# One graph layer on one Trainium2 core: histogram from batched one-hots, projections moved beside the sort, kinds counted from the sorted keys

## The chip, the core and the metric

The kernel runs on one of the eight cores of a Trainium2 chip (trn2). TensorE (PE) is the matmul engine, VectorE (DVE) the elementwise one, ScalarE (ACT) does activations and copies, GpSimd (POOL) issues the indexed transfers here, SyncE (SP) the plain ones. The time is the device time of one execution in microseconds (us); the metric is its median over runs.

## The reference, cut to what matters

There are 6,250 nodes with 128 features and 200,000 edges, each with a source, a destination and one of three kinds. An edge's message is an attention of its source over its destination's eight heads, plus an embedding of the kind; projected messages are summed by source, added to x and normalised.

```python
Q, K, V = (x @ W.T + b).reshape(-1, 8, 32) for each of the three
scores = einsum('ehd,egd->ehg', Q[src], K[dst]) / sqrt(32)
msg = einsum('ehg,egd->ehd', softmax(scores), V[dst]).reshape(-1, 256)
out_e = (msg + edge_emb[kind]) @ Wo.T + bo
x = layernorm(x + segment_sum(out_e, src, 6250))
```

## The kernel before

The work is in four blocks, one after another; between two blocks all engines meet at a barrier. A node number is 128 * hi + lo, with 49 values of hi.

**Block 1** (L119 to L463) does two things at once. DVE turns source and kind of each edge into 128-wide columns (L405 to L420: 26 turns through PE), and for each of 98 groups of 16 columns builds one-hots in bf16: L433 compares an iota row of 147 (kind and hi together) with a [P, 1] scalar, L432 does the same over 128 values of lo. ACT builds 7 of the 16 lo one-hots in two steps each (L263, L260). PE multiplies each pair into a histogram in PSUM (L325), 1568 matmuls of 147 columns. Each time two groups are done, PE also projects one of 49 node tiles to Q, K and V (L335 for the bias, L336 for the weights), ACT copies it out (L251) and SP stores it (L195, L196). Each edge column has its own scalar, so there is one DVE instruction for each one-hot:

```python
for k in range(GT):                                              # L430
    if k >= ACT_TILES:
        dve.tensor_scalar(oh_lo[:, par, k, :], iota_row[:, 0:P], win[:, par, 0, k:k + 1], None, ALU.is_equal)
    last = dve.tensor_scalar(oh_kh[:, par, k, :], iota_row[:, :], win[:, par, 1, k:k + 1], None, ALU.is_equal)
```

At the end (L445 to L462) the counts of three kinds are added up to the degree of each node, its spare slots (`spare`) and its output row (`node_row`). ACT starts zeroing `sums` and `firsts` in DRAM at once (L242, L244). The counts by kind stay in SBUF for block 4.

**Block 2** (L466 to L695) sorts 262,144 keys. DVE fills the keys (L567 to L589): source << 15, kind << 13, destination, with padding to full blocks of eight slots. Meanwhile POOL zeroes the buffers kv, qd and qg (L519 to L521). The bitonic sort runs on DVE alone (L594, L595: minimum and maximum of 1024 elements each), but for six turns of the whole key array by PE (L530) that DVE and ACT copy back (L637, L552). From the sorted keys DVE then decodes sources and slots (L658, L660) and derives, with three exchanges with PE, the row of each block in its window (L664 to L694).

**Block 3** (L698 to L1056) runs 239 supers of 128 blocks of 8 slots. Each has one indexed gather of Q rows and eight of K/V rows by POOL (L819, L827), scores and values on PE, softmax steps on ACT and DVE, and the spreading of the weights by SP's DMAs (L783). DVE transposes the messages into `mt` (L986) and builds the membership matrix (L989); PE sums blocks of one source (L934), ACT copies the result (L855), SP stores it to `sums` (L770) and its last row to `firsts` (L771). The kv ring has 5 places: POOL waits at L824 for the values five supers back.

**Block 4** (L1059 to L1220) adds `firsts` into `sums`, gathers 49 tiles of 128 rows (L1115), transposes them on PE (L1127), copies (L1160), multiplies by Wo (L1135). DVE adds, for each tile, counts times the three kind rows (L1198, three instructions in a chain of dependence over `xs`), then PE's product (L1205), and normalises in 4 chunks (L1210 to L1220), with squares and roots on ACT.

## Time and profile before

| | us |
|---|---|
| median of 3 runs (4021.16 to 4030.89) | 4024.68 |
| the profiled execution, its own time | 4022.74 |
| its span, first to last instruction | 4020.9 |
| block 1, to the start of block 2 | 0 to 496.5 |
| block 2 | 496.5 to 990.8 |
| block 3 | 990.8 to 3906 |
| block 4 | 3906 to 4020.9 |

| engine | busy us | share of the span |
|---|---|---|
| DVE | 3025.3 | 75% |
| POOL | 2295.4 | 57% |
| PE matmul | 2254.5 | 56% |
| ACT | 2101.2 | 52% |

The share of an engine is a mean over four blocks with different limits, so each block is to be read for itself. PEclk is the granted clock of TensorE: 1.00 is 2.4 GHz, 0.50 is 1.2 GHz, and a value between is a mix of both over the stretch.

### The profile page before, as it was taken

The page shows a single profiled execution, that of the slowest core. Times are in us where ns is not written, and L with a number is a line of the kernel's source. Part 1 is how long each engine was busy: PE and PEld are TensorE (multiplying, and loading weights), DVE is VectorE, ACT ScalarE, POOL GpSimd, SP SyncE. Part 2 cuts the span into 40 slices and gives each one's busy share as a digit, 9 for nine tenths or more (in the row PEclk, how much of TensorE's full clock was granted, in tenths as well). Part 3 has the DMA queues.
Part 4 walks back from the last instruction along what each step waited for, and adds up shares of the span by engine and source line. Part 5 has one row for each costly group of instructions (what it writes and reads, how often), then busy time and mean ns, then how long its engine had stood idle before and what let it go on. Part 6 is the DMA issues. An engine that isn't in the chain of part 4 may idle for free. (4 is left out here: it accounts for less than half of the span.)

```text
span 4020.9 us, 132047 instructions
## 1 busy us (share of the span) xinstructions
PE 2254.5 (56%) x48832; PEld 1923.5 (48%) x48832; DVE 3025.3 (75%) x6579; ACT 2101.2 (52%) x6563; POOL 2295.4 (57%) x2220
## 2 busy tenths in 40 slices
PE   4676600011466666666666666666666666666655
PEld 3444400011465555555556565555555555655544
DVE  7999999987666677676767776667766777677747
ACT  4998700001555556555556555556555556556532
POOL 0000010000777777777777777777777777777735
PEclk9888855555677788777877787778787788888777
DMA  3111100000788888888888888888888888873343
GB/s 112 51 54 50 58 18 0 0 0 27 208 225 227 225 227 226 223 226 225 227 222 224 227 225 225 226 225 227 225 225 224 224 226 228 225 202 62 57 85 98
DMA packets 372941, 652.50 MB, mean 162 GB/s; under 512 B 155209, under 2 KB 222763, under 8 KB 372364
## 3 DMA queue, kind: packets, MB, share of 16 engines
q0 software_dynamic: 167168, 445.03, 41.3%
q1 hardware_dynamic: 198508, 193.43, 17.5%
q8 instruction: 416, 6.82, 0.8%
q10 hardware_dynamic: 6816, 6.95, 0.5%
q14 instruction: 33, 0.27, 0.0%
HBM read 551.72 MB, written 62.43 MB: 153 GB/s over the span
## 5 line engine op out<-in xcount | busy, mean ns | idle before, releaser
L827 POOL DMA_INDIRECT kv<-kv_tab,slot_idx x1912 | 1970.3, 1030 | 586.5 <-issue 556.3
L920 PE MATMUL po<-ad,kv 128*32 128x128 f32 x30592 | 1295.4, 347 | 812.7 <-DMA ad<-at 810.1
L863 ACT ACTIVATE ex<-sx 32x128 f32<-32x128 f32 x3824 | 1174.9, 307 | 1013.4 <-DVE sx L1036 926.3
L920 PEld LDWEIGHTS po<-ad,kv 128*32 128x32 f32 x30592 | 1230.7, 144 | 914.5 <-issue 912.4
L975 DVE STREAM_TRANSPOSE kt<-kv 128x1024 f32<-128x1024 f32 x478 | 588.9, 1232 | 105.8 <-PE ps L904 70.2
L819 POOL DMA_INDIRECT qg<-q_tab,blk_src x239 | 243.8, 1020 | 550.2 <-DMA blk_src<-head_src 477.7
L904 PE MATMUL ps<-kt,qd 128*32 128x64 f32 x15296 | 431.6, 231 | 221.2 <-issue 153.4
L986 DVE STREAM_TRANSPOSE mt<-po 128x256 f32<-128x256 f32 x239 | 106.0, 443 | 571.1 <-PE po L920 537.9
L904 PEld LDWEIGHTS ps<-kt,qd 128*32 128x32 f32 x15296 | 330.2, 115 | 313.1 <-issue 293.8
L848 ACT ACTIVATE qd<-qt 32x256 f32<-32x256 f32 x956 | 395.7, 414 | 97.8 <-DVE qt L968 50.9
L1004 DVE TENSOR_REDUCE den<-ex 128x64 f32<-128x512 f32 x239 | 251.2, 1051 | 183.0 <-ACT ex L863 139.4
L433 DVE TENSOR_SCALAR oh_kh<-iota_row,win 128x147 bf16<-128x147 bf16 x1568 | 348.0, 255 | 3.5
L1031 DVE TENSOR_TENSOR at<-ex,rm 128x512 f32<-128x512 f32 x478 | 306.5, 681 | 15.9 <-DMA ad<-at 14.9
L519 POOL MEMSET kv<- 128x20480 f32 x1 | 17.2, 17159 | 491.7 <-POOLq L119 491.7
L263 ACT ACTIVATE off<-iota_row,win 128x128 bf16<-128x128 bf16 x686 | 257.1, 388 | 72.4 <-DVE win L427 71.4
L530 PE MATMUL turn_ps<-ident,keys 128*128 128x128 f32 x96 | 22.0, 423 | 443.9 <-DVEq L634 443.9
L552 ACT ACTIVATE keys<-turn_ps 128x512 f32<-128x512 f32 x12 | 7.2, 598 | 457.9 <-PE turn_ps L530 457.9
L1023 DVE TENSOR_REDUCE mx<-sx 128x64 f32<-128x512 f32 x239 | 244.4, 1023 | 0.0
L530 PEld LDWEIGHTS turn_ps<-ident,keys 128*128 128x128 f32 x96 | 19.7, 227 | 445.9 <-DVEq L634 445.9
L432 DVE TENSOR_SCALAR oh_lo<-iota_row,win 128x128 bf16<-128x128 bf16 x882 | 218.0, 247 | 0.0
L325 PE MATMUL hist<-oh_kh,oh_lo 128*128 128x147 bf16 x1568 | 139.2, 249 | 137.4 <-DVE oh_kh L433 137.4
L594 DVE TENSOR_TENSOR keys<-keys 128x1024 f32<-128x1024 f32 x161 | 197.2, 1225 | 5.5
(176 smaller groups left out, 2417.0 us busy)
## 6 DMA issues: line engine op xcount, KB each, us to landing
ad<-at SPq DMA_DIRECT2D x1912, 64.0 KB
kv<-kv_tab,slot_idx POOLq DMA_INDIRECT x1912
sums<-summed SPq DMA_DIRECT2D x239, 128.0 KB
kv_tab<-qkv SPq DMA_DIRECT2D x49, 256.0 KB, 2.0
sums<-zero ACTq DMA_DIRECT2D x1, 6528.0 KB, 29.2
q_tab<-qkv SPq DMA_DIRECT2D x49, 128.0 KB, 1.7
qg<-q_tab,blk_src POOLq DMA_INDIRECT x239
firsts<-summed SPq DMA_DIRECT2D x239, 1.0 KB
```

The lines of the kernel that those rows point to most:

```text
L263: act.activation(off[:, k, :], iota_row[:, 0:P], ACT.Square, scale=-1.0, bias=win[:, par, 0, k:k + 1]).then_inc(apart, 1)
L433: last = dve.tensor_scalar(oh_kh[:, par, k, :], iota_row[:, :], win[:, par, 1, k:k + 1], None, ALU.is_equal)
L819: gp.indirect_dma_start(out=qg[:, k % 2, :], out_offset=None, in_=q_tab, in_offset=bass.IndirectOffsetOnAxis(ap=blk_src[:, k:k + 1].bitcas ...
L827: gp.indirect_dma_start(out=kv[:, r, j, :], out_offset=None, in_=kv_tab, in_offset=bass.IndirectOffsetOnAxis(ap=slot_idx[:, k, j:j + 1].bi ...
L848: last = act.activation(qd[r, k % 2, :, H * q:H * q + H], qt[r, :, :], ACT.Copy)
L863: last = act.activation(ex[32 * q:32 * q + 32, k % 2, :, :, :].rearrange("p (f i) g h -> p i f g h", i=BT)[:, x], sx[32 * x:32 * x + 32, k ...
L904: last = pe.matmul(ps[32 * i:32 * i + 32, k % 2, half, :, SLOTS * b:SLOTS * b + SLOTS], qd[:, k % 2, BPT * (BT * half + i) + b, :], kt[:, ...
L920: last = pe.matmul(po[32 * x:32 * x + 32, k % 2, P * half:P * half + P], kv[:, k % RING, j, HD + g * DH:HD + (g + 1) * DH], ad[:, k % 2, : ...
L975: dve.transpose(kt[:, half, :, :, :].rearrange("p i g r -> p i (g r)"), kv[:, k % RING, BT * half:BT * half + BT, 0:HD]).then_inc(k_turned, 1)
L1004: summed_up = tick(dve.tensor_reduce(den[:, :, :], ex[:, was, :, :, :].rearrange("p j g h -> p j h g"), AX.X, ALU.add))
L1023: most = tick(dve.tensor_reduce(mx[:, :, :], sx[:, par, :, :].rearrange("p (f g) c -> p f c g", f=2), AX.X, ALU.max))
L1031: last = dve.tensor_tensor(at[:, odd, :, :, :], ex[:, was, :, :, :], rm[:, odd, :, :].unsqueeze(2).to_broadcast([P, TPS, H, H]), ALU.mult)
```

## The change

**Block 1** keeps only the histogram, without kinds. The sources are loaded as [125, 1600] (`field`, a load that block 2 used to do) and used as they lie; lo and hi become bf16 arrays. For each of 50 groups of 32 edge columns DVE builds all the one-hots with two two-source instructions, with the edge as the innermost dimension: 49 x 32 elements for hi, 128 x 32 for lo. PE takes one edge's column of each, so both operands have a step of 32 bf16 elements (64 bytes). ACT and the node projections are gone from it.

**Block 2** takes over, beside the sort: the turns of the weights, all 49 projections on PE, ACT and SP, and the zeroing of `sums` and `firsts` (ACT's DMAs). kv, qd and qg are zeroed by ACT behind the projections instead of POOL. The key array is filled by one memset with a ready pattern. PE waits for the last projection ahead of the first turn of the keys. After the sort DVE extracts the kinds and compares them with three values (2048 elements each), PE counts them by block in 48 bf16 matmuls, ACT copies the counts to `blk_kinds`.

**Block 3**: one more DVE copy of 128 x 3 for each super puts the counts beside `mt`; the product has 259 columns instead of 256, and rows of `sums` and `firsts` have 272 floats (1088 bytes) instead of 256.

**Block 4**: the kinds' rows are no longer added by DVE. A third transpose (3 columns) and a third accumulating matmul (3 rows deep) on PE and a second small copy on ACT do it. There are 5 chunks instead of 4, the last of 5 tiles.

```diff
-GT = 16
-GROUPS = 2 * (-(-E // (2 * GT * P)))
+GT = 32
+GROUPS = EW // GT
+ROW = HD + 16
...
@@ block 1, DVE @@
+                dve.tensor_copy(iota_wide[:, :, :], iota_row[:, :].unsqueeze(2).to_broadcast([P, P, GT]))
...
+                dve.wait_ge(fields_in, 16)
+                link(dve.tensor_scalar(code[0:EP, :], field[0:EP, 0, :], P - 1, None, ALU.bitwise_and))
+                link(dve.tensor_copy(lo_b[0:EP, :], code[0:EP, :]))
+                link(dve.tensor_scalar(code[0:EP, :], field[0:EP, 0, :], 7, None, ALU.logical_shift_right))
+                link(dve.tensor_copy(hi_b[0:EP, :], code[0:EP, :]))
...
-                    for k in range(GT):
-                        if k >= ACT_TILES:
-                            dve.tensor_scalar(oh_lo[:, par, k, :], iota_row[:, 0:P], win[:, par, 0, k:k + 1], None, ALU.is_equal)
-                        last = dve.tensor_scalar(oh_kh[:, par, k, :], iota_row[:, :], win[:, par, 1, k:k + 1], None, ALU.is_equal)
+                    to = bass.ds(g * GT, GT)
+                    dve.tensor_tensor(oh_hi[0:EP, par, :, :], iota_wide[0:EP, 0:NT, :],
+                                      hi_b[0:EP, to].unsqueeze(1).to_broadcast([EP, NT, GT]), ALU.is_equal)
+                    dve.tensor_tensor(oh_lo[0:EP, par, :, :], iota_wide[0:EP, :, :],
+                                      lo_b[0:EP, to].unsqueeze(1).to_broadcast([EP, P, GT]), ALU.is_equal).then_inc(onehots, 1)
@@ block 1, PE @@
-                        last = pe.matmul(hist[:, 0:KCOLS], oh_lo[:, par, k, :], oh_kh[:, par, k, :],
+                        last = pe.matmul(hist[:, 0:NT], oh_lo[0:EP, par, :, k], oh_hi[0:EP, par, :, k],
                                          start=False, stop=False, skip_group_check=True)
@@ block 2, PE, ahead of the turns of the keys (the projections' code is moved as it was) @@
+                for t in range(4):
+                    tile(t, t % 2)
+                with pe.Fori(2, NT // 2) as i:
+                    for par in range(2):
+                        tile(2 * i + par, par)
+                tile(NT - 1, 0)
+                project(NT - 1, 0)
+                pe.wait_ge(qkv_copied, NT)
@@ block 2, PE, behind them @@
+                pe.wait_ge(kinds_set, 1)
+                for k in range(KINDS):
+                    for h in range(2):
+                        c = 2 * k + h
+                        for j in range(SLOTS):
+                            blocks = of_kind[:, k, :].rearrange("p (h b j) -> p h b j", h=2, j=SLOTS)[:, h, :, j]
+                            last = pe.matmul(kind_ps[:, c // 4, (c % 4) * P:(c % 4 + 1) * P], blocks, ident_bf[:, :],
+                                             start=(j == 0), stop=(j == SLOTS - 1))
@@ block 2, ACT, behind the copies of the projections @@
+                act.activation(kv[:, :, :, :].rearrange("p a b c -> p (a b c)"),
+                               zero_1[:, 0:1].to_broadcast([P, RING * TPS * 2 * HD]), ACT.Copy)
@@ block 2, DVE: filling the keys @@
-                link(dve.memset(key_i, PADKEY))
-                link(dve.tensor_scalar(key_i, key_i, ROW_SHIFT, None, ALU.logical_shift_left))
+                link(dve.memset(keys[:, 0, :], PAD_FLOAT))
...
-                link(dve.tensor_scalar(key_i, key_i, DST_MASK, None, ALU.bitwise_or))
...
-                link(dve.tensor_scalar(key_i, key_i, KEY_BASE, None, ALU.bitwise_or))
@@ block 2, DVE: behind the sort @@
+                for k in range(KINDS):
+                    last = dve.tensor_scalar(of_kind[:, k, :], kind_i[:, :], float(KINDS - k), None, ALU.is_equal)
+                last.then_inc(kinds_set, 1)
@@ block 3 @@
+                        dve.tensor_copy(mt[:, was, HD:].unsqueeze(2),
+                                        blk_kinds[:, :].rearrange("p (k h n) -> p k h n", k=KINDS, h=2)[:, :, c % 2, at_super])
-                    pe.matmul(pb[:, 0:HD], member[:, k % 2, :], mt[:, k % 2, :], start=True, stop=True).then_inc(blocks_summed, 1)
+                    pe.matmul(pb[:, 0:HD + KINDS], member[:, k % 2, :], mt[:, k % 2, :], start=True, stop=True).then_inc(blocks_summed, 1)
@@ block 4 @@
-            CHUNKS = 4
-            edge = [c * NT // CHUNKS for c in range(CHUNKS + 1)]
+            edge = [0, 13, 25, 36, 44, NT]
+            CHUNKS = len(edge) - 1
+                    pe.transpose(pt4[0:KINDS, k, HD:HD + P], ms[:, r, HD:HD + KINDS], ident[:, :]).then_inc(ms_turned, 1)
+                    pe.matmul(py4[:, k, 0:D], kst[:, k, :], kindw[:, :], start=False, stop=True).then_inc(out_done, 1)
+                    act.activation(kst[:, t % 2, :], pt4[0:KINDS, t % 2, HD:HD + P], ACT.Copy).then_inc(mst_copied, 1)
-                            kind_added[t] = tick(dve.scalar_tensor_tensor(xs[:, t, :], kindw[:, k, :], counts[:, k, t:t + 1],
-                                                                          xs[:, t, :], ALU.mult, ALU.add))
```

## Rows read from the trace of the kernel before

**Rows 1.** Windows: us, then busy us (instructions) of each engine, PEclk, DMA share, GB/s.
```profile
10.00:25.00 15.00, 3.62 (x14) 2.92 (x14) 1.38 (x2) 1.28 (x1) 0.00 (x0) 1.00 1.15 360
100.00:480.00 380.00, 260.51 (x1766) 185.30 (x1764) 377.00 (x2319) 341.45 (x1289) 0.00 (x0) 0.89 0.14 52
600.00:900.00 300.00, 10.92 (x48) 9.83 (x48) 286.64 (x249) 3.59 (x6) 0.00 (x0) 0.52 0.00 0
...
1500.00:1600.00 100.00, 62.49 (x1630) 53.98 (x1634) 71.20 (x113) 56.80 (x171) 77.16 (x75) 0.83 0.82 225
```
**Rows 2.** Groups of instructions, by form, block 1: the one-hots on DVE.
```profile
L433 DVE TENSOR_SCALAR oh_kh<-iota_row,win 128x147 bf16<-128x147 bf16 x1568 | 348.0, 255 | 3.5
L432 DVE TENSOR_SCALAR oh_lo<-iota_row,win 128x128 bf16<-128x128 bf16 x882 | 218.0, 247 | 0.0
```
**Rows 3.** Timeline, end of block 1 and start of block 2: start us, us.
```profile
50.64 0.17 DVE L427 COPY win<-lo_c 128x16 f32<-128x16 f32 x1
...
475.72 1.05 PEld L325 LDWEIGHTS hist<-oh_kh,oh_lo 128*128 128x128 bf16 x16 [2.31 <-DVE oh_kh L433]
...
484.58 1.53 PEld L325 LDWEIGHTS hist<-oh_kh,oh_lo 128*128 128x128 bf16 x16 [3.38 <-DVE oh_kh L433]
...
486.45 0.31 DVE L445 COPY counts<-hist 128x147 f32<-128x147 f32 x1 [1.92 <-PE hist L325]
...
496.49 17.16 POOL L519 MEMSET kv<- 128x20480 f32 x1 [491.73 <-POOLq L119]
...
498.78 15.95 DVE L568 TENSOR_SCALAR keys<-keys 128x2048 int32<-128x2048 int32 x1
...
518.91 1.23 DVE L581 TENSOR_SCALAR keys<-keys 128x2048 int32<-128x2048 int32 x1
...
528.40 1.23 DVE L594 TENSOR_TENSOR keys<-keys 128x1024 f32<-128x1024 f32 x1
529.54 1.22 DVE L595 TENSOR_TENSOR keys<-keys 128x1024 f32<-128x1024 f32 x1
```
**Rows 4.** Timeline, the decoding behind the sort and the start of block 3.
```profile
979.08 2.01 DVE L660 TENSOR_SCALAR place<-keys 128x2048 int32<-128x2048 int32 x1
...
987.78 0.42 DVE L687 COPY blk_pos<-turn_ps 128x256 f32<-128x256 f32 x1 [2.22 <-PE turn_ps L543]
...
990.92 13.95 ACT L880 ACTIVATE ad<-zero_c 128x8192 f32<-128x8192 f32 x2 [32.28 <-DVE zero_c L1046]
```
**Rows 5.** Timeline: ACT's DMA issue in block 1, and projections on PE.
```profile
2.67 19.96 ACTq L244 DMA_DIRECT2D firsts<-zero  x1
...
489.28 0.81 PE L336 MATMUL pq<-wt,xt 128*128 128x384 f32 x2
...
489.93 0.81 PE L335 MATMUL pq<-bias,top 128*128 128x384 f32 x2
```
**Rows 6.** The turns of the keys by PE: duration ns min/median/max, first and last start us.
```profile
L530 PE MATMUL turn_ps<-ident,keys x96: 317/421/478, 836.7 to 958.4; 128*128 128x128 f32 x96
```
**Rows 7.** Block 3: POOL's gathers in the stretch 1500 to 3500 us, and over the whole span.
```profile
L827 POOL DMA_INDIRECT kv<-kv_tab,slot_idx x1331 | 1375.2, 1033 | 409.0 <-issue 386.6 <-PE po L920 22.4
...
L827 POOL DMA_INDIRECT kv<-kv_tab,slot_idx x1912: 996/1002/2442, 996.1 to 3866.8; - x192
```
**Rows 8.** Block 4: the kinds' group on DVE, and the timeline of single steps.
```profile
L1198 DVE SCALAR_TENSOR_TENSOR xs<-kindw,counts,xs 128x128 f32<-128x128 f32 x147 | 42.6, 344 | 5.5 <-DMA xs<-in_x_dram 5.5
...
3925.75 1.08 POOL L1115 DMA_INDIRECT ms<-sums,node_row  x1 [3.10 <-DMA sums<-fs,first_row]
...
3931.78 1.06 PE L1135 MATMUL py<-wot,mst 128*128 128x128 f32 x4
...
3932.64 0.64 PE L1127 MATMUL pt<-ident,ms 128*128 128x128 f32 x2
...
3941.97 0.61 PE L1135 MATMUL py<-wot,mst 128*128 128x128 f32 x4
...
4004.28 0.29 DVE L1205 TENSOR_TENSOR xs<-py,xs 128x128 f32<-128x128 f32 x1 [0.48 <-PE py L1135]
```

More of the change, by code:

```diff
@@ new lines, in _, with count @@
+            @block.tensor
+            def _(pe):
+                pe.wait_ge(zero_bf_set, 1)
+                pe.matmul(hist[:, 0:NT], zero_bf[:, :], zero_bf[:, 0:NT], start=True, stop=False, skip_group_check=True)
+                def count(g, par):
+                    pe.wait_ge(onehots, g + 1)
+                    for k in range(GT):
+                        last = pe.matmul(hist[:, 0:NT], oh_lo[0:EP, par, :, k], oh_hi[0:EP, par, :, k],
+                                         start=False, stop=False, skip_group_check=True)
+                    last.then_inc(counted, 1)
+                for par in range(2):
+                    count(par, par)
+                with pe.Fori(1, GROUPS // 2) as i:
+                    for par in range(2):
+                        count(2 * i + par, par)
+                pe.wait_ge(consts, 5)
+                pe.wait_ge(busy_set, 1)
+                pe.matmul(prefix[:, 0, 0:NT], above[:, :], busy[:, :], start=True, stop=True)
+                pe.matmul(prefix[:, 1, 0:NT], ones[:, :], busy[:, :], start=True, stop=True).then_inc(prefixed, 1)
@@ new lines, in _, with turn_x @@
+                pe.wait_ge(emb_in, 16 * KINDS)
+                pe.wait_ge(bias_in, 64)
+                pe.matmul(turn_ps[0:KINDS, 3, 0:D], ones[0:1, 0:KINDS], bo_row[:, :], start=True, stop=False)
+                for c in range(2):
+                    last = pe.matmul(turn_ps[0:KINDS, 3, 0:D], embt[:, c, :], wot[:, c, :], start=False, stop=(c == 1))
+                last.then_inc(kindw_done, 1)
+                pe.wait_ge(wt_copied, 1)
+                pe.wait_ge(kindw_copied, 1)
+                def turn_x(t, par):
+                    pe.wait_ge(x_in[par], 16 * (t // 2 + 1) if isinstance(t, int) else 8 * (t - par) + 16)
+                    if not isinstance(t, int) or t >= 1:
+                        pe.wait_ge(xt_copied, t)
+                    pe.transpose(px[:, 0:P], xin[:, par, :], ident[:, :]).then_inc(x_turned, 1)
@@ new lines, in project @@
+                def project(t, par):
+                    pe.wait_ge(xt_copied, t + 1)
+                    if not isinstance(t, int) or t >= 2:
+                        pe.wait_ge(qkv_copied, t - 1)
+                    for c in range(2):
+                        cols = slice(c * HALF, (c + 1) * HALF)
+                        to = turn_ps[:, 2 * par + c, 0:HALF]
+                        pe.matmul(to, top[:, :], bias[:, cols], start=True, stop=False)
+                        last = pe.matmul(to, xt[:, par, :], wt[:, cols], start=False, stop=True)
+                    last.then_inc(qkv_done, 1)
```

600 lines of the change are left out of this document (249 added, 351 removed).

## The prediction

> **What bounds the kernel now.** I read the windows first, then the groups of block 1, the timeline across the joints of the blocks, the waits of POOL in block 3 and the timeline of block 4. Block 1 is DVE's: in 380 us of it DVE is busy 377 us, with 2319 instructions [rows 1]. These are the one-hots, 882 and 1568 of them [rows 2]: each is short (128 or 147 elements, about 250 ns with overlap), so the count of instructions costs, not the bytes. From the first window copy at 50.6 to the copy of the counts at 486.45 it takes 435.8 us [rows 3]; PE, ACT and the projections lie beside it. Block 2 is DVE's too (286.6 of 300 us [rows 1]), and its start has a stall: a shift of 2048 elements took 15.95 us, where one of the same shape takes 1.23 us; POOL's memset of kv, 17.16 us long, runs at that time [rows 3]. Block 3 is set by POOL's issue of gathers: 1331 in 2000 us are 12.02 us for eight, busy 1375.2 us and 386.6 us of plain issue, while only 22.4 us went to waiting for PE [rows 7]. In block 4 DVE is nearly always busy, 147 of its instructions for the kinds [rows 8].
>
> **1. Start of block 1.** Today 50.6 us pass before the first one-hot, behind turns of columns and loads that share the DMA engines with the zeroing of sums. After: 0.8 MB of sources at the 360 GB/s of the second stretch [rows 1] are 2.2 us, with start and landing about 5; beside it the wide iota, 4096 elements; then four passes over 1600 elements at 1.23 us for 2048 [rows 3], 3.9 us. I take 11 us (bounds 8 and 20): -39.6.
>
> **2. Histogram on DVE.** A group of 32 columns has (49 + 128) x 32 = 5664 elements in two instructions. No row has a two-source instruction in bf16. From above: the two-source f32 step of the sort, 1024 elements in 1.14 us from start to start [rows 3], gives 6.3 us a group and 315 us for 50. From below: one-source in 32 bits, 2048 elements in 1.23 us [rows 3], 0.6 ns an element or 3.4 us a group, less the fixed part of a short instruction, which the long one-hots need only twice; without it 0.55 ns, 3.1 us, 155 us. By element width the second is nearer, as 16-bit operands can hardly be moved more slowly than 32-bit ones; the row of 147 against that of 128 elements, 8 ns for 19 more [rows 2], says so as well. DVE: 155 to 170, upper end 315.
>
> By the Trainium skill, VectorE: DVE Perf Modes, section on the perf-mode tier table, tensor_tensor in bf16 within SBUF runs at two elements a cycle and f32 at one. By that page a group takes 5664 / 2 / 0.96 ns = 2.95 us plus two starts, an estimate of 155 us for the histogram. That sentence is no part of the sum.
>
> **3. Histogram on PE.** 1600 pairs of load and matmul. Today 16 loads stand in 1.05 us at the high clock, 66 ns a pair, and in 1.53 us, 96 ns, where part of it runs at the low one [rows 3]; there the 147 moving columns set the pitch, now 49. 32 x 66 ns = 2.1 us, less than DVE's 3.1: hidden. But both operands now have a step of 64 bytes. The nearest row is DVE's: the placing of slots reads with a large step and takes 2.01 us for 2048 elements against 1.23 us for the same size without [rows 3, 4], a factor of 1.63. 66 x 1.63 = 108 ns gives 3.45 us a group and 172 us; at 96 ns x 1.63 it is 250 us. Between DVE's 160 and PE's 172 I take 165 us, and 2.5 us for PE's last group. So the copy of the counts comes at 11 + 167.5 = 178.5 instead of 486.45.
>
> The Trainium skill speaks against this layout: Advanced Engine Details and Errata, section SBUF Cachelines, says that accesses which hit another 16-byte line each time pay a penalty. Our step is 64 bytes, so every column of weights would pay; on DVE the 2.01 us against 1.23 us agrees. If the page holds for PE in full it is rival A.
>
> **4. From the counts to block 2.** Today 10.0 us (486.45 to 496.49), with a wait for PE behind three projections. After, the prefix products come at once and two additions are gone: 5 us (3 to 8). Block 2 starts at 183.5 instead of 496.5: **-313.**
>
> **5. Keys.** 31.9 us today from 496.5 to the first exchange [rows 3]. POOL's memset goes, so 15.95 us go with the instruction that it held (it isn't needed with the ready pattern), about 1 us of another held one, and two passes of 1.23 us. New: four small memsets and one pass over the pads, 0.9 us. **-18.5**; the first exchange starts at 197.
>
> **6. The sort** takes 450.7 us and stays. What moves beside it: for a tile four products of two records, one product each 0.65 us at the high clock [rows 5], 2.6 us and 0.3 for the turn of x, 2.9 us; 49 tiles 142 us, at the low clock 284. ACT was held 20 us in issuing the zeroing [rows 5] and will be again, ahead of the copies. Then the fills of kv, qd and qg, 23040 elements at 13.95 us for 16384 [rows 4], 20 us. With 6 us for turning weights ACT is free at 183.5 + 6 + 20 + 142 + 20 = 372, at the low clock 514. The first turn of keys comes 308 us behind the first exchange (836.7 - 528.4 [rows 3, 6]), at 505. Cost nothing; cover 133 us; if it were gone, each us of lateness would be one of DVE. SP's q and kv stores have only the projections in their queue, and its first request behind them is the one for the sorted keys. The zeroing of sums also ends far ahead of block 3.
>
> **7. Behind the sort.** DVE: a small copy, four extractions of 512 and three comparisons of 2048, at 1.23 us [rows 3]: 5.3 us, from above at 2.01 [rows 4] 8.6. Then 48 loads and matmuls at 66 to 96 ns, 3.2 to 4.6 us, with a step penalty 7.5; then ACT's two copies, 1 us. Today the same place has a wait of 2.2 us and 2 us of DVE behind it [rows 4], which now run beside PE. **+8.5** (8 to 17).
>
> **8. Block 3.** The copy of 128 x 3 joins 239 supers behind the transpose of mt; the membership matrix, the transpose of q and all of DVE's body queue behind it, PE's sum waits for the matrix, and SP's store for that. DVE has 29 of 100 us free [rows 1], and POOL waits for PE little. 0.1 us of lateness on 1 super in 10 and some rows 6% longer: **+2**, from 0 to rival C.
>
> **9. Block 4.** DVE loses 42.6 us of work [rows 8], 0.87 us a tile, and is no longer the bound. Next are POOL, 1.32 us a gather (1375.2 + 386.6 over 1331 [rows 7]), and PE. At the low clock PE's four records of the product keep it from 3931.78 to 3932.64 [rows 8], 0.86 us, 0.215 a record; with two transposes 1.3 us a tile. At the high clock the four take 0.61 where the others take 1.06 [rows 8], in proportion 0.8 to 0.9 a tile. The third transpose and product are half as much again: 1.95 to 2.05 and 1.3 us. The first tiles run at the low clock as today: 5 x 2.05 + 44 x 1.33 = 69 us, and 4 to 5 where DVE's chunks hold both product buffers: 74, with 3 of landing for the first gather 77, against 78.5 today (3925.75 to the last sum at 4004.28 [rows 8]). ACT's second copy hides behind PE. The tail is some 1 us shorter, as a small last chunk is eaten up by the chunk before it, which now finishes there too. **-3** (-12 to +25, that with a low clock throughout).
>
> **Sum:** -313 - 18.5 + 8.5 + 2 - 3 = -324. Against the profiled execution's own time of 4022.7 that is 3698.7; the median lies 2 us above it, so 3700.
>
> **Rivals.**
>
> *A, the strided operands make PE the bound of block 1.* For it: the factor 1.63 on DVE; against: PE has room, as it is hidden up to 97 ns a pair. At 110 to 156 ns a pair it takes 176 to 250 us; middle 130 ns, 208 us: 3743. Chance 0.17.
>
> *B, DVE runs the bf16 comparisons at the rate of the sort,* because the second source is a repeated row. Histogram 315 us: 3850. Chance 0.09.
>
> *C, slower: the new copy locks POOL out in block 3.* Place: DVE's copy in SBUF against POOL's gathers, the same sharing that stretched the shift of 1.23 us to 15.95. The longest gather is 2442 ns against 996 [rows 7], so the dearest collision costs 1.45 us; one in each super is 346 us, giving 4044. It decides from 1.36 us a super on (324 / 239). Against: today's copies cost on average 37 ns a gather, and this one has 3 elements. Chance 0.02.
>
> *D, the projections do not hide beside the sort.* Only at the low clock throughout (+9), or if the chain from load to turn to copy to store keeps today's 8.9 us a tile (435.8 / 49): ready at 665 instead of 505, +160, 3860. Against: each step is double-buffered, and PE did four tiles without a gap once the one-hots had ended. Chance 0.03.
>
> **How the numbers follow.** The forecast case has 0.69 and its own range 3685 to 3722. About 0.2% (8 us) is what a measurement of this kernel can tell from no change. Low end: histogram at 155 and block 4 at its best, 3680. High end: takes in A with 250 us, 3790; left out are B, C and D with 0.14, and a little below. Faster 0.97 (all but C and a rest), same 0.01, slower 0.02.
>
> **What would show it.** Right: first group at about 11 us, two instructions a group, together 3.1 us; pairs on PE under 97 ns; first exchange near 197; ACT's fill ended ahead of 400; the first turn of keys without a wait on projections; 12.0 us a super; no DVE row for kinds in block 4, POOL and PE near 1.3 us a tile. Wrong: a comparison of 4096 elements that takes over 3 us (B), DVE waiting for the count (A), gathers with a mean over 1.1 us (C), a wait of DVE at the first turn (D).

## The result, and the profile after

The kernel takes 3776.9 us (median of 4 runs, 3771.5 to 3782.2) against 4024.6: a ratio of 0.9383, 95% interval 0.9364 to 0.9401. The forecast was 3700, its range 3680 to 3790: the time is inside it, and 77 us above the forecast. The profiled execution took 3774.8 us, 76.1 more than the sum of the forecast (3698.7). The joints between the blocks show where they are:

| us in the profile | before | after | moved by | forecast |
|---|---|---|---|---|
| block 2 starts | 496.5 | 188.9 | -307.6 | -313 |
| first exchange of the sort | 528.4 | 202.1 | -326.3 | -331.5 |
| block 3 starts | 990.8 | 671.3 | -319.5 | -323 |
| block 3's length | 2915.3 | 2948.2 | +32.9 | +2 |
| block 4's length | 114.8 | 153.6 | +38.8 | -3 |

So blocks 1 and 2 together came within 4 us of the forecast (-319.5 against -323), and blocks 3 and 4, which were priced at nearly nothing, gave 72 us back.

**Blocks 1 and 2.** The timeline of the first one-hots and of two groups in the middle; beside [rows 2], where a one-hot was an instruction of its own, two instructions now make those of 32 columns:

```profile
9.29 0.99 DVE L229 TENSOR_SCALAR code<-field 125x1600 int32<-125x1600 int32 x1 [4.33 <-DMA field<-in_src_dram]
13.50 0.98 DVE L241 TENSOR_TENSOR oh_hi<-iota_wide,hi_b 125x1568 bf16<-125x1568 bf16 x1
...
104.26 0.98 DVE L241 TENSOR_TENSOR oh_hi<-iota_wide,hi_b 125x1568 bf16<-125x1568 bf16 x1 [0.38 <-PE hist L194]
105.16 2.28 DVE L243 TENSOR_TENSOR oh_lo<-iota_wide,lo_b 125x4096 bf16<-125x4096 bf16 x1
107.39 0.98 DVE L241 TENSOR_TENSOR oh_hi<-iota_wide,hi_b 125x1568 bf16<-125x1568 bf16 x1
107.49 6.27 PEld L194 LDWEIGHTS hist<-oh_hi,oh_lo 125*128 125x128 bf16 x64 [0.45 <-DVE oh_lo L243]
...
185.03 0.21 DVE L252 COPY whole<-hist 128x49 f32<-128x49 f32 x1 [3.41 <-PE hist L194]
```

The two engines tie: 64 loads (two groups) in 6.27 us are 98 ns a pair and 3.14 us a group. DVE's two instructions, 0.98 and 2.28 us long, overlap a little and take 3.13 us from start to start (104.26 to 107.39). Each waits about 0.4 us for the other once in two groups. Over the whole histogram that makes 3.43 us a group ((185.03 - 13.50) / 50), PE's last group included. The projections hid as forecast: ACT's fills ended at 365.6, and the first turn of the keys came at 510.7, released by DVE and not by a projection:

```profile
364.94 0.61 ACT L491 ACTIVATE qg<-zero 128x512 f32<-128x512 f32 x1
...
510.68 1.73 PE L420 MATMUL turn_ps<-ident,keys 128*128 128x128 f32 x7 [165.44 <-DVEq L587]
```

**Block 3.** POOL's gathers in the stretch 1500 to 3500 us, for [rows 7]: the Q rows before, then K/V and Q rows after:

```profile
L819 POOL DMA_INDIRECT qg<-q_tab,blk_src x166 | 167.0, 1006 | 50.6 <-issue 43.3 <-PE po L920 7.3
...
L792 POOL DMA_INDIRECT kv<-kv_tab,slot_idx x1316 | 1357.6, 1032 | 419.2 <-issue 383.3 <-PE po L885 36.0
L784 POOL DMA_INDIRECT qg<-q_tab,blk_src x165 | 173.7, 1053 | 50.3 <-issue 46.0 <-PE po L885 4.3
```

A gather of K/V rows is as long as before (1032 ns against 1033), but there are 15 fewer in the same 2000 us, some 20 us of gathers at 1.32 us each. POOL waited 36.0 us instead of 22.4 for PE's values to free a buffer, and the gathers of Q rows were busy 6.7 us longer (1053 ns each against 1006).

**Block 4.** Windows of before (in the first two rows the clock rises, in the last two it has fallen again) and of after, the columns as in [rows 1]:

```profile
3925.00:3935.00 10.00, 5.70 (x25) 5.05 (x26) 2.95 (x12) 1.81 (x5) 7.14 (x7) 0.50 0.27 80
3945.00:3955.00 10.00, 5.98 (x40) 4.42 (x39) 9.67 (x28) 3.93 (x8) 7.87 (x8) 1.00 0.27 82
...
3965.00:3975.00 10.00, 6.88 (x36) 6.35 (x36) 9.84 (x28) 3.38 (x7) 6.44 (x7) 0.66 0.50 146
...
3985.00:3995.00 10.00, 7.31 (x37) 6.55 (x35) 9.73 (x28) 3.51 (x7) 5.24 (x6) 0.55 0.41 124
```

```profile
3640.00:3650.00 10.00, 7.89 (x30) 6.02 (x30) 0.58 (x2) 2.12 (x8) 6.52 (x7) 0.50 0.35 98
3650.00:3750.00 100.00, 100.00 (x376) 77.88 (x376) 33.26 (x62) 28.00 (x90) 42.93 (x42) 0.50 0.26 74
```

Before, PE was busy 57 to 73% of these windows, and its granted clock rose to 1.00 (2.4 GHz) some 30 us into the block. It did not stay there: with nothing but full-size instructions it fell to 0.66 and 0.55 in two later windows. After, PE's records cover 100.00 of 100.00 us, and it stays at 0.50 (1.2 GHz) throughout. One tile in the timeline, with the first gather of the block and the last sum of DVE around it:

```profile
3638.72 1.07 POOL L1085 DMA_INDIRECT ms<-sums,node_row  x1 [3.14 <-DMA sums<-fs,first_row]
...
3662.27 0.69 PE L1097 MATMUL pt<-ident,ms 128*128 128x128 f32 x2
3662.75 0.42 PE L1098 MATMUL pt<-ident,ms 128*3 128x128 f32 x1
3662.96 1.06 PE L1105 MATMUL py<-wot,mst 128*128 128x128 f32 x4
3663.95 0.79 PE L1106 MATMUL py<-kindw,kst 3*128 3x128 f32 x2
3663.97 1.00 POOL L1085 DMA_INDIRECT ms<-sums,node_row  x1 [1.41 <-PE pt L1098]
3664.68 0.69 PE L1097 MATMUL pt<-ident,ms 128*128 128x128 f32 x2
...
3760.52 0.29 DVE L1163 TENSOR_TENSOR xs<-py,xs 128x128 f32<-128x128 f32 x1 [1.58 <-PE py L1106]
```

A tile takes 2.41 us (3662.27 to 3664.68) of PE alone; the gathers (POOL) now wait for PE's transposes, 1.41 us each. From the first gather to the last sum it is 121.8 us, where it was 78.5.

### The profile page after: what moved, and what is told of

It reads as the page before. It is cut to its first block and busy times, and to the rows that moved or that the text cites. A ratio compares the mean times of both kernels' runs of the same rounds, so it can differ in the third digit from the quotient of the medians.

```text
span 3773.0 us, 127757 instructions
## 1 busy us (share of the span) xinstructions
PE 2337.1 (62%) x49027; PEld 2006.6 (53%) x49027; DVE 2711.7 (72%) x4077; ACT 1790.2 (47%) x5251; POOL 2284.6 (61%) x2218
## 3 DMA queue, kind: packets, MB, share of 16 engines
q8 instruction: 425, 6.96, 0.8%
## 5 line engine op out<-in xcount | busy, mean ns | idle before, releaser
L792 POOL DMA_INDIRECT kv<-kv_tab,slot_idx x1912 | 1972.4, 1032 | 607.9 <-issue 553.8
L869 PE MATMUL ps<-kt,qd 128*32 128x64 f32 x15296 | 442.0, 231 | 247.8 <-issue 157.9
L784 POOL DMA_INDIRECT qg<-q_tab,blk_src x239 | 252.0, 1054 | 558.4 <-DMA blk_src<-head_src 485.9
L813 ACT ACTIVATE qd<-qt 32x256 f32<-32x256 f32 x956 | 395.8, 414 | 108.1 <-DVE qt L933 67.1
L547 DVE TENSOR_TENSOR keys<-keys 128x1024 f32<-128x1024 f32 x161 | 197.3, 1225 | 5.5
L548 DVE TENSOR_TENSOR keys<-keys 128x1024 f32<-128x1024 f32 x161 | 196.3, 1219 | 0.0
L899 PE MATMUL pb<-mt,member 128*128 128x259 f32 x478 | 174.2, 448 | 22.3 <-issue 5.2
L983 DVE STREAM_TRANSPOSE sx<-ps 128x512 f32<-128x512 f32 x239 | 157.1, 657 | 27.9 <-PE ps L869 25.2
L194 PE MATMUL hist<-oh_hi,oh_lo 125*128 125x49 bf16 x1600 | 163.1, 278 | 20.6 <-DVE oh_lo L243 20.2
L194 PEld LDWEIGHTS hist<-oh_hi,oh_lo 125*128 125x128 bf16 x1600 | 156.3, 150 | 27.3 <-DVE oh_lo L243 26.9
L820 ACT ACTIVATE summed<-pb 128x259 f32<-128x259 f32 x239 | 92.3, 386 | 158.7 <-PE pb L899 153.5
L1004 DVE TENSOR_TENSOR sx<-sx,mx 128x512 f32<-128x512 f32 x239 | 163.3, 683 | 0.0
```

Of the source, the lines that this page charges most:

```text
L194: last = pe.matmul(hist[:, 0:NT], oh_lo[0:EP, par, :, k], oh_hi[0:EP, par, :, k], start=False, stop=False, skip_group_check=True)
L547: tick(dve.tensor_tensor(to_lo, lo, hi, ALU.min))
L784: gp.indirect_dma_start(out=qg[:, k % 2, :], out_offset=None, in_=q_tab, in_offset=bass.IndirectOffsetOnAxis(ap=blk_src[:, k:k + 1].bitcas ...
L792: gp.indirect_dma_start(out=kv[:, r, j, :], out_offset=None, in_=kv_tab, in_offset=bass.IndirectOffsetOnAxis(ap=slot_idx[:, k, j:j + 1].bi ...
L813: last = act.activation(qd[r, k % 2, :, H * q:H * q + H], qt[r, :, :], ACT.Copy)
L869: last = pe.matmul(ps[32 * i:32 * i + 32, k % 2, half, :, SLOTS * b:SLOTS * b + SLOTS], qd[:, k % 2, BPT * (BT * half + i) + b, :], kt[:, ...
```

## The experiments

Each starts from the kernel after the change. Lengths of blocks 3 and 4 are read from one profiled execution each, from the first load of block 3 to the load of the first rows of windows, and from there to the end.

### Block 4: what holds the clock

**Without the product of the counts.**

```diff
-                        pe.matmul(py4[:, k, 0:D], mst[:, k, c * P:(c + 1) * P], wot[:, c, :], start=(c == 0), stop=False)
-                    pe.matmul(py4[:, k, 0:D], kst[:, k, :], kindw[:, :], start=False, stop=True).then_inc(out_done, 1)
+                        last = pe.matmul(py4[:, k, 0:D], mst[:, k, c * P:(c + 1) * P], wot[:, c, :], start=(c == 0), stop=(c == 1))
+                    last.then_inc(out_done, 1)
```

> Leaves out the product of the kind counts in block 4 (three rows, one a tile), so that the kinds' term is missing from the output; the three-column transpose and its copy stay. Block 4 took 153.6 us after the change and 114.8 before it, with the granted clock at 0.50 from 3650 to 3750 us. Theory 1 (instructions that fill only a corner of TensorE hold its clock down, and the product is the one): the granted clock rises to 1.0 within block 4, and the block takes 110 to 120 us. Theory 1b (the transpose is the one): the clock stays at 0.50, five of six instructions a tile are left, 49 x 0.40 = 20 us less, about 134 us. Rival (the clock was low on entry and stays so, whatever is issued): 134 us too, and the transpose left out instead gives the same.

**Without the three-column transpose.**

```diff
-                    pe.transpose(pt4[0:KINDS, k, HD:HD + P], ms[:, r, HD:HD + KINDS], ident[:, :]).then_inc(ms_turned, 1)
+                    last.then_inc(ms_turned, 1)
...
-                    act.activation(kst[:, t % 2, :], pt4[0:KINDS, t % 2, HD:HD + P], ACT.Copy).then_inc(mst_copied, 1)
...
+                dve.memset(kst[:, :, :], 0.0).then_inc(kst_set, 1)
```

> Leaves out the transpose of the three columns of counts and their copy in block 4; the three-row product stays and multiplies zeros, so that the kinds' term is missing from the output. Theory 1 (the product is what holds the clock): the clock stays at 0.50, five instructions a tile, about 134 us. Theory 1b (the transpose is): the clock rises, 110 to 120 us. If both or neither hold it, this kernel and the one without the product come out alike: 134 us each if either alone is enough to hold it down, 110 to 120 each if it takes both.

**Both of full size.**

```diff
-ROW = HD + 16
+ROW = HD + 32
...
-                    pe.transpose(pt4[0:KINDS, k, HD:HD + P], ms[:, r, HD:HD + KINDS], ident[:, :]).then_inc(ms_turned, 1)
+                    pe.transpose(pt4[:, k, HD:HD + P], ms[:, r, ROW - P:ROW], ident[:, :]).then_inc(ms_turned, 1)
...
-            kst = sb("kst", [KINDS, 2, P], FP32, c4)
+            kst = sb("kst", [P, 2, P], FP32, c4)
...
-                act.activation(kindw[:, :], turn_ps[0:KINDS, 3, 0:D], ACT.Copy).then_inc(kindw_copied, 1)
+                act.activation(kindw[96:96 + KINDS, :], turn_ps[0:KINDS, 3, 0:D], ACT.Copy).then_inc(kindw_copied, 1)
```

> The same result by the same number of instructions, each of full size: the last 128 columns of a row (now of 288 numbers) are transposed, with the three counts at the end of them, and the product runs over 128 rows, of which all but three meet zero weights. Theory 1 and 1b (small instructions hold the clock down): the granted clock rises to 1.0 as it did before the change, and block 4 takes 112 to 122 us, some 35 us less than the 153.6 after the change, although TensorE does no less. Rival (six instructions a tile instead of four are simply too much, or the clock is low on entry): 153 to 156 us with the clock at 0.50.

**A busy start of the block.**

```diff
+                for n in range(48):
+                    pe.matmul(py4[:, 1, 0:D], ident[:, :], wot[:, n % 2, :], start=True, stop=True)
                 pe.wait_ge(firsts_in, 16)
```

> The kernel after the change, with 48 products of full size (results unused) put at the start of block 4, while TensorE would wait for the first gather. Theory 1: the clock may rise during them but falls back to 0.50 once the tiles with their two small instructions run, block 4 150 to 156 us. Rival (the clock is low on entry and can't rise once the tiles run with their short gaps): it is high from the first tile and stays, about 115 to 120 us.

Each of the four kernels was run once. Measured, with the same window of 50 us (3660 to 3710) from three of the traces, in the order no product, no transpose, both of full size:

| | whole | block 4 | granted clock |
|---|---|---|---|
| after the change | 3774.8 | 153.6 | 0.50 |
| no product | 3731.6 | 108.1 | 0.86 |
| no transpose | 3774.0 | 143.6 | 0.50 |
| both full size | 3739.7 | 107.6 | 0.97 |
| busy start | 3790.5 | 160.3 | 0.50 |

```profile
3660.00:3710.00 50.00, 36.18 (x230) 29.79 (x228) 27.79 (x50) 22.67 (x72) 39.13 (x34) 0.86 0.44 123
```

```profile
3660.00:3710.00 50.00, 50.00 (x184) 39.58 (x183) 16.25 (x32) 11.54 (x26) 24.45 (x23) 0.50 0.28 79
```

```profile
3660.00:3710.00 50.00, 40.16 (x306) 35.89 (x304) 27.11 (x49) 23.26 (x75) 38.80 (x36) 0.97 0.46 130
```

In the two with the high clock block 4 took some 108 us, a little under the 110 to 122 that were expected. Theory 1 holds, and it is the product: without it the clock rises, without the transpose it does not (143.6 us, five instructions a tile at 1.2 GHz; 134 was expected). The third row decides against "simply too much work": as many instructions as after the change, each larger, run 46 us faster, since 306 records pass in 50 us, where after the change 376 took 100. PE was less busy there (40.16 of 50 us) and had the high clock; with the three-row product it was busy all the time and had the low one. The busy start was no clean test, and its block took 160.3 us, outside the 150 to 156 of theory 1, as the added products held up the sums that the first gather needs. The window 3630 to 3640 shows the clock at 0.78 and the next at 0.91, but then PE waited 14 us for the first gather and the tiles began at 0.50 again; that they stayed there fits theory 1, but it would also fit a rival that needs a high clock on entry. The full-size pair refutes that rival by itself, since it too began at 0.50.

The Trainium skill says in TensorE: Matmul & The Clock Gate, Part 1 on the clock gate, that the gate sets the clock by how busy the array has lately been. By that, an engine whose records cover 100.00 of 100.00 us would have the high clock; here it had the low one, and the measurement decides.

### Block 3: where 33 us went

Four profiled runs with an unchanged block 3 (the kernel itself and three of those above) took 2948.2, 2950.9, 2956.7 and 2957.5 us, the one with rows of 288 numbers 2958.5. The two experiments on block 1 further down took 2954.9 and 2961.9. So the cost is nearer 40 than 33, with some 10 us of spread. Before was profiled once, 2915.3.

**Without the copy of the counts.** The columns of `mt` are zeroed once instead:

```diff
-                        dve.tensor_copy(mt[:, was, HD:].unsqueeze(2),
-                                        blk_kinds[:, :].rearrange("p (k h n) -> p k h n", k=KINDS, h=2)[:, :, c % 2, at_super])
```

> Leaves out the copy of the three counts into the sums' operand in block 3 (one VectorE operation a super; the three columns are set to zero once), so the kinds' term is missing from the output; the rows keep their 272 numbers and the product its 259 columns. Block 3 took 2948 us (profiled) after the change, 2915 before it, and in three profiled runs of variants with the same block 3 it took 2950 to 2958. Theory 2 (the copy on VectorE's chain lets VectorE fall behind now and then, so that GpSimd waits longer for buffers): block 3 comes back to 2913 to 2922 us, the whole to about 3742 us. Rival (the wider product and the wider rows written, or mere order of events from the earlier start): block 3 stays within 5 us of 2950, the whole near 3777 us.

**Counts summed by PE.** The copy goes as well, and behind the product of 256 columns stands

```diff
+                    pe.matmul(pb[:, HD:HD + KINDS], member[:, k % 2, :],
+                              blk_kinds[:, :].rearrange("p (k h n) -> p k h n", k=KINDS, h=2)[:, :, k % 2, at_super],
+                              start=True, stop=True).then_inc(blocks_summed, 1)
```

> The same result, with the counts summed by a second small product a super on TensorE (128 rows, three columns, straight from the table of counts) in place of the copy on VectorE. Theory 2 (it is VectorE's chain that the copy burdens): block 3 2913 to 2930 us, the whole 3742 to 3760. Rival (any more work between the values and the sums costs as much, or the cost is of the wider rows): 2945 to 2965 us, the whole 3775 to 3795. If small products also hold TensorE's clock down here, the granted clock of block 3 falls under its 0.7 to 0.8 and the block takes over 2990 us.

The first took 3784.3 us (3780.3 to 3787.5), block 3 2954.6; the second 3790.9 (3785.7 to 3791.3), block 3 2963.1. Theory 2 falls: the copy costs nothing that can be seen, and moving it to PE costs a little. A gather of K/V rows took 1029 ns on average in both (1500 to 3500 us), against 1032 after the change, so nothing speaks for a collision with POOL. The second run also says something on block 4. Its granted clock in block 3 was as after the change (second row: counts summed by PE), so a product of three columns doesn't hold the clock down when it has 128 rows:

```profile
1000.00:3500.00 2500.00, 1624.56 (x39962) 1419.57 (x39962) 1759.85 (x2965) 1428.57 (x4312) 1912.25 (x1847) 0.79 0.79 211
```

```profile
1000.00:3500.00 2500.00, 1632.21 (x40062) 1487.71 (x40055) 1730.96 (x2740) 1422.78 (x4293) 1885.00 (x1835) 0.78 0.79 211
```

**Rows as before,** no kinds in blocks 3 and 4:

```diff
-ROW = HD + 16
+ROW = HD
...
-                    pe.matmul(pb[:, 0:HD + KINDS], member[:, k % 2, :], mt[:, k % 2, :], start=True, stop=True).then_inc(blocks_summed, 1)
+                    pe.matmul(pb[:, 0:HD], member[:, k % 2, :], mt[:, k % 2, :], start=True, stop=True).then_inc(blocks_summed, 1)
```

> Leaves the kinds out of blocks 3 and 4 altogether: rows of 256 numbers, no copy, a product of 256 columns, four instructions a tile in block 4; blocks 1 and 2, the order of the keys with them, stay as after the change. Six profiled runs with the block 3 of the change took 2948 to 2962 us for it, one of before 2915. Theory 2b (what lengthens block 3 is the wider rows, their stores and product): 2912 to 2925 us. Rival theory 4 (the order of the keys: within a node the kind now comes ahead of the destination, and the padding slots now come first instead of last, so that the gathers fetch other rows in other slots): 2948 to 2962 us stays. In either case block 4 takes 105 to 115 us, and the whole 3695 to 3710 by theory 2b, 3730 to 3745 by theory 4.

**Keys in the order of before.**

```diff
-ROW_SHIFT, KIND_SHIFT = 15, 13
+ROW_SHIFT, DST_SHIFT, KIND_SHIFT = 15, 2, 0
...
+                link(dve.tensor_scalar(field[0:EP, 2, :], field[0:EP, 2, :], DST_SHIFT, None, ALU.logical_shift_left))
                 link(dve.tensor_tensor(low[0:EP, :], low[0:EP, :], field[0:EP, 2, :], ALU.bitwise_or))
```

> The same result and the same instructions, but for one more shift on VectorE: the kind goes into the two lowest bits of the key, below the destination, so that within a node the edges are sorted by destination and the padding slots come last, as before the change. Theory 4 (order of the keys): block 3 2912 to 2925 us, the whole 3740 to 3750. Rival theory 2b (wider rows) or the place of the buffers in memory: 2948 to 2962 us, the whole 3777 to 3787, the shift's 1.7 us among it.

Block 3 took 2943.2 us with the old rows (whole 3731.6, of which the profiled run was the fastest at 3721.8), and 2953.6 with the old order (3780.6, 3775.2 to 3788.3). Neither theory explains it. 2943.2 lies between what theory 2b and its rival expected, so the wider rows may cost some us, within the spread; but with not a trace of the change left in the body of block 3, it is still some 28 us longer than before.

What was left was what stands ahead of the block. The timeline of PE at the top of its loop, which comes back every ten supers, before and after (start and length, and in brackets the idle time ahead and what ended it):

```profile
1502.03 1.86 PE L904 MATMUL ps<-kt,qd 128*32 128x64 f32 x64 [5.19 <-issue]
1503.08 1.25 DVE L975 STREAM_TRANSPOSE kt<-kv 128x1024 f32<-128x1024 f32 x1 [2.87 <-PE ps L904]
1505.17 0.38 ACT L855 ACTIVATE summed<-pb 128x256 f32<-128x256 f32 x1 [4.42 <-PE pb L934]
```

```profile
1432.31 1.50 PE L869 MATMUL ps<-kt,qd 128*32 128x64 f32 x44 [6.59 <-issue]
1433.45 1.25 DVE L940 STREAM_TRANSPOSE kt<-kv 128x1024 f32<-128x1024 f32 x1 [3.93 <-PE ps L869]
1435.27 0.86 PE L869 MATMUL ps<-kt,qd 128*32 128x64 f32 x20 [1.47 <-issue]
1436.25 0.72 DVE L983 STREAM_TRANSPOSE sx<-ps 128x512 f32<-128x512 f32 x1 [1.13 <-PE ps L869]
1437.42 0.39 ACT L820 ACTIVATE summed<-pb 128x259 f32<-128x259 f32 x1 [7.36 <-PE pb L899]
```

After its jump back PE has nothing to execute for 4 to 6.6 us, in both kernels ("issue": it waits for nothing that the profile shows). Before, the 64 products of the first scores then come in one burst. After, 44 come, and then a second wait, on which DVE's transpose of the scores hangs. This second wait comes at 21 turns of the loop from 940 to 3376 us, 1.0 to 2.7 us each, 36 us together. The queue of instructions in the page of the profile has the size of what is fetched:

```profile
q8 instruction: 425, 6.96, 0.8%
```

6.96 MB in 425 packets are 16.4 KB each. The Trainium skill, Advanced Engine Details and Errata, section ISA Cache, has a line of 16 KB and counts 256 instructions to it. The size agrees; that it is 256 instructions no run here shows by itself. If PE waits where such a piece ends, the place of the loop within a piece decides which work is cut in two, and it depends on how many instructions stand ahead (theory 5). One kernel already spoke for it: with the counts summed by PE, seven small products more stand ahead of the loop. A product is a load and a product for each of two passes, so these are 28 instructions, or 14 records with their loads. There the burst was of 31 and 33 instead of 44 and 20, that is, cut 13 records earlier.

**Moving the end of the piece,** together with the cure for block 4:

```diff
                 pe.wait_ge(qkv_copied, NT)
+                for n in range(28):
+                    pe.matmul(px[:, 0:8], top[:, :], bias[:, 0:8], start=True, stop=True)
```

> The same result; the full-size transpose and product in block 4, and 28 small products with unused results on TensorE between the projections and the first turn of the sort, where it idles: 112 instructions more ahead of the loop of block 3 (a load and a product for each of two passes). Theory 5 (every ten supers TensorE jumps back to the top of its loop and waits for its instructions; they come in pieces of 16.4 KB, 256 instructions of 64 bytes, and after the change the first piece ends inside the scores of the first super, after 44 of 64 products, with a second wait of 1.5 to 1.9 us): now some 240 instructions are left in the first piece, the scores come in one burst of 64 with one wait of 5 to 6 us before it, and block 3 takes 2912 to 2932 us, the whole 3695 to 3715. Rival (the two waits cost nothing beyond what one costs, and the place of the buffers or the earlier work is the reason): one wait in the trace, but block 3 2948 to 2962, the whole 3730 to 3745. A second rival (the pieces are not counted so): the burst of 44 and 20 stays. Block 4 in every case 105 to 112 us.

**The same with 53 products,** and with only the product of block 4 widened:

```diff
+                for n in range(53):
+                    pe.matmul(px[:, 0:8], top[:, :], bias[:, 0:8], start=True, stop=True)
...
-            kst = sb("kst", [KINDS, 2, P], FP32, c4)
+            kst = sb("kst", [P, 2, P], FP32, c4)
...
-                    act.activation(kst[:, t % 2, :], pt4[0:KINDS, t % 2, HD:HD + P], ACT.Copy).then_inc(mst_copied, 1)
+                    act.activation(kst[0:KINDS, t % 2, :], pt4[0:KINDS, t % 2, HD:HD + P], ACT.Copy).then_inc(mst_copied, 1)
```

> The same result; in block 4 the three-column transpose stays and only the product is of full size (128 rows, all but three zero), and 53 small products, 212 instructions, stand ahead of the loop of block 3, which puts the end of the first piece some 142 instructions into the loop, right behind the scores of the first super, as it was before the change. Theory 5: block 3 2912 to 2932 us, like the other kernel of this pair; the rival: 2948 to 2962. Block 4: if the product's few rows alone held the clock down, 105 to 115 us at a clock near 1.0, and the whole 3695 to 3718 by theory 5 (3730 to 3748 by its rival); if the two small instructions share it, 130 us and more.

| | where PE's second wait falls | POOL waits for PE's values | block 3 | whole, median |
|---|---|---|---|---|
| before | none seen | 28.7 us | 2915.3 | 4024.6 |
| after | in the scores | 49.8 | 2948.2 | 3776.9 |
| 53 products | in the sums' product, right behind the scores | 58.5 | 2938.8 | 3720.0 (3709.6 to 3727.4) |
| 28 products | none ahead of the values | 20.7 | 2918.8 | 3698.8 (3692.9 to 3705.2) |

POOL's column covers 2600 us of each and counts the gathers of K/V rows. The two timelines, 28 products first:

```profile
1303.23 1.93 PE L874 MATMUL ps<-kt,qd 128*32 128x64 f32 x64 [5.68 <-issue]
1305.09 1.23 PE L904 MATMUL pb<-mt,member 128*128 128x259 f32 x2
```

```profile
1308.33 1.93 PE L874 MATMUL ps<-kt,qd 128*32 128x64 f32 x64 [6.63 <-issue]
1311.42 1.02 PE L904 MATMUL pb<-mt,member 128*128 128x259 f32 x2 [1.16 <-issue]
```

Theory 5 holds with 28 products: the wait inside the scores is gone and block 3 is within 4 us of before, although it does all that the change added. The clean pair is this kernel and the one with both of full size, which differ in the 28 products alone: block 3 2918.8 against 2958.5, the whole 3698.8 against 3739.7. POOL's wait for PE's values fell from 61.7 to 20.7 us in that pair, by 41.0, as much as the block got shorter (39.7). With 53, the second wait stands at the product of the sums, and the length (2938.8) lies outside what either theory expected, between the two cases: a second wait there costs about half, in one kernel. Two things stay open. POOL's wait was longest there (58.5 us), although the block was shorter than after the change; and the 53 were chosen to put the end where it was taken to be before, but before no second wait is seen, so where its piece ended isn't known. The run also settles block 4: 107.5 us at 0.92 with the small transpose kept, so the three-row product alone held the clock down.

The kernel with 28 products has a ratio to before of 0.9185 (0.9168 to 0.9202), that with 53 of 0.9235 (0.9213 to 0.9257). Both beat both kernels, and the first is 78 us below the change as made.

### Block 1: what a step of 64 bytes costs

**One-hots laid out edge by edge.**

```diff
-            oh_lo = sb("oh_lo", [P, 2, P, GT], BF16, c1)
+            oh_lo = sb("oh_lo", [P, 2, GT, P], BF16, c1)
...
-                                      lo_b[0:EP, to].unsqueeze(1).to_broadcast([EP, P, GT]), ALU.is_equal).then_inc(onehots, 1)
+                                      lo_b[0:EP, to].unsqueeze(2).to_broadcast([EP, GT, P]), ALU.is_equal).then_inc(onehots, 1)
```

> The one-hots of a group of 32 are laid out edge by edge, so that each product reads 128 and 49 columns that lie side by side instead of 64 bytes apart; VectorE then broadcasts the key along the innermost dimension. In the kernel after the change a pair of load and product takes 98 ns (64 in 6.3 us), a group of VectorE 3.27 us. Theory 3 (the step of 64 bytes is what makes the pair 98 ns): within a burst 32 pairs take 2.1 to 2.5 us (66 to 78 ns a pair). Rival (a load of 128 columns and its product take 98 ns however they lie): 3.1 us a burst. VectorE's group: 3.3 us if its doubled rate needs only 16-bit operands, about 5.9 us (177 columns x 32 at 1.04 ns) if it needs the innermost step of each operand, the histogram then 295 to 305 us instead of 171.5.

**Loads and streams exchanged.**

```diff
-                        last = pe.matmul(hist[:, 0:NT], oh_lo[0:EP, par, :, k], oh_hi[0:EP, par, :, k],
+                        last = pe.matmul(hist[0:NT, 0:P], oh_hi[0:EP, par, :, k], oh_lo[0:EP, par, :, k],
```

> The same result, with the 49 high one-hots loaded as weights and the 128 low ones streamed, and the counts turned once at the end; the step of 64 bytes stays. Theory 3 (the strided read is paid for in both operands alike, 177 columns a pair): a pair stays at 95 to 101 ns and the histogram at 171 to 174 us. Rival (the load of 128 strided columns is the slow part and the stream is not): a pair takes 75 to 90 ns, PE waits for VectorE after each group, and the histogram takes 165 to 168 us, 50 groups at VectorE's own 3.27. Second rival (a streamed column with a step costs more than a loaded one): over 110 ns a pair, 180 us and more.

The timeline of the first, then of the second:

```profile
25.94 1.78 DVE L241 TENSOR_TENSOR oh_hi<-iota_wide,hi_b 125x1568 bf16<-125x1568 bf16 x1
26.08 1.52 PE L194 MATMUL hist<-oh_hi,oh_lo 125*128 125x49 bf16 x32 [4.52 <-DVE oh_lo L243]
27.65 4.42 DVE L243 TENSOR_TENSOR oh_lo<-iota_wide,lo_b 125x4096 bf16<-125x4096 bf16 x1
```

```profile
24.65 0.98 DVE L245 TENSOR_TENSOR oh_hi<-iota_wide,hi_b 125x1568 bf16<-125x1568 bf16 x1 [4.29 <-PE hist L196]
31.71 0.97 DVE L245 TENSOR_TENSOR oh_hi<-iota_wide,hi_b 125x1568 bf16<-125x1568 bf16 x1 [3.88 <-PE hist L196]
```

Side by side, 32 pairs take PE 1.52 us, 47 ns a pair against 98: theory 3 holds, and more strongly than expected. But DVE, for which only the repeated key has moved to the innermost dimension (iota and result lie side by side as before), needs 4.42 us instead of 2.29 for the same 4096 elements, 6.04 us a group from start to start, 302 us for 50, and the whole is 3913.8 us. Exchanged, a group takes 7.06 us (24.65 to 31.71), 220 ns a pair, and the whole 3972.1: the second rival holds, a streamed column with a step is the dear one. Both kernels were run once. If a pair is a fixed part and so much a streamed column, 98 ns for 49 and 220 for 128 make 1.54 ns a column and 22 ns; that is a line through two points, between which the loaded columns changed too, from 128 to 49, and what the load alone pays wasn't measured.

## Why the prediction was right, and where not

**The whole** lies in the stated range, but by luck. The forecast case's own range was 3685 to 3722, and 3776.9 is 55 us above it. It is inside the whole range only because the high end took in rival A with 250 us for the histogram, and that did not happen: the time came from steps 8 and 9.

**Steps 1 to 5** (block 2's start and the keys) stand. The 360 GB/s of step 1 stand in the first stretch of [rows 1], not the second. One-hots began at 13.5 instead of 11 us. DVE's two instructions took 3.13 us from start to start where 3.1 was worked out, 157 us for 50 groups and so within its 155 to 170. The taken 108 ns a pair was near the measured 98, but by two errors that cancelled: a contiguous pair is 47 ns, not 66, and the factor for the step is 2.1, not 1.63. Rival A didn't come to pass, though by little: PE is hidden up to 97 ns a pair, and at 98 the two engines wait for each other in turn, some 0.2 us a group. The histogram took 171.5 us where 167.5 was taken. By the estimate from the Trainium skill (VectorE: DVE Perf Modes, the tier table) a group was 2.95 us and two starts; measured are 3.13 with the starts, so the doubled rate holds, 6% above that figure. Rival B had the right price for a case that this layout avoids: 302 us measured, 315 forecast, once the repeated key is the innermost dimension.

**Steps 6 and 7** stand: 451.1 us of sort against 450.7, projections hidden, and +6.4 us behind the sort where +8.5 was forecast (the 48 products took 5.0 us).

**Step 8, the copy in block 3, failed.** It was right that the copy costs nearly nothing (without it block 3 is as long), and rival C found no support. But it looked only at what the change puts into the block: +2, and +32.9 was measured. The rest comes from outside: with another number of instructions ahead of PE's loop, its second wait falls into the first scores, and 28 idle products ahead of it bring the block back from 2958.5 to 2918.8 us. The forecast named no such term.

**Step 9, block 4, failed, and it is the larger part.** It said -3 and, for "a low clock throughout", +25 as its bound; it was that case, and +38.8. "The first tiles run at the low clock as today" carried the old rise of the clock over to a new mix of instructions; the three-row product kept it from rising. And the tile at the low clock was mis-sized: 1.95 to 2.05 us was taken from records of one product, 2.41 measured (3662.27 to 3664.68), with 0.79 us for the two records of the product of three rows, where the four of the full products take 1.06. 49 x 2.41 and 3 us for the first landing are 121 us, against 121.8 measured from the first gather to the last sum. The block exceeds its bound by only 14 us, not by 49 x 0.4 = 20, mostly because the tail behind the last sum was 4.1 us shorter (12.5 against 16.6), where 1 was forecast.

With both cured by means that have nothing to do with the histogram, the kernel takes 3698.8 us. Block 3 takes 2918.8 us then (2917.3 by the forecast) and block 4 109.6 (111.8 by the forecast).

## What to carry to other kernels

A product of few rows isn't a cheap addition to a stretch of TensorE work: look at the granted clock of the stretch first, and pad the operand with zeros if the stretch loses the high one. When the length of a loop changes though nothing in it did, look at the "issue" waits of each engine at the top of the loop, and whether a second wait cuts its first work in two; a few idle instructions ahead may move it. A layout is to be priced for the writer and the reader together: here the step of 64 bytes doubles PE's pair and halves DVE's instruction.

## What the hardware showed that was not expected

- TensorE stayed at 1.2 GHz for over 100 us in which it was busy 100.00 of 100.00 us, with one three-row product among six instructions; with 128 rows it was at 0.92 to 0.97 of full speed in the same 50 us. A product of three columns and 128 rows left the clock of block 3 as it was (0.78 against 0.79). Why the rows matter is not shown.
- 28 idle products far ahead of PE's loop moved block 3 from 2958.5 to 2918.8 us, 1.4%, and with it a second wait of PE at the top of the loop.
- A two-source bf16 instruction of DVE took 2.29 us for 4096 elements with the repeated operand on an outer dimension, and 4.42 with it on the innermost.
- A pair of bf16 load and product took 98 ns with a step of 64 bytes and 47 without (128 loaded, 49 streamed columns), and 220 with the step and 128 columns streamed: some 1.5 ns a streamed column, an estimate from two points.
